# Second half's softplus steps on GpSimd, remainders of the output weights on VectorE

**Profiler page.** How to read it: one execution, slowest core, us unless ns; L and a number is a source line. 1 busy time by engine, 2 the same in 40 slices (tenths; PEclk the granted TensorE clock), 3 DMA queues, 4 the chain that set the end, 5 groups by cost and what they waited for, 6 DMA issues and landing times.

```text
span 549.4 us, 8816 instructions
## 1 busy us (share of the span) xinstructions
PE 529.0 (96%) x3278; PEld 463.3 (84%) x3278; DVE 451.1 (82%) x665; ACT 331.2 (60%) x522; POOL 96.3 (18%) x142
## 2 busy tenths in 40 slices
PE   7996998899999999999999999999999999999995
PEld 6883676676778999999999999999999989899984
DVE  4997579786688789977997899879978998988765
ACT  6785656656464655665457656654586566576642
POOL 5305515265320000000040000000500000140003
PEclk9999899999999999999999999999999999999998
DMA  8323011300120342233333212333332123323602
GB/s 256 112 95 116 0 58 39 115 2 0 77 78 1 116 154 81 111 116 116 116 116 107 81 51 109 116 116 116 115 115 78 54 92 146 112 85 112 210 2 76
DMA packets 12858, 51.71 MB, mean 94 GB/s; under 512 B 1680, under 2 KB 1680, under 8 KB 9744
## 3 DMA queue, kind: packets, MB, share of 16 engines
q1 hardware_dynamic: 12816, 51.16, 27.1%
HBM read 49.05 MB, written 2.10 MB: 93 GB/s over the span
## 4 chain that ended last, share of the span: by engine, by line
PE 85%; DVE 6%; issue 3%; ACT 2%; DMA 2%; POOL 1%; SPq 0%; POOLq 0%; ACTq 0%; DVEq 0%
PE bank L499 26%; PE bank L501 26%; PE bank L500 26%; DVE xbc L1288 3%; PE bank L506 2%; PE bank L612 1%; PE bank L616 1%; DMA down_raw<-in_firsts_w 1%; PE bank L602 1%; PE bank L622 1%; DMA resid<-in_x 1%; DVE pair_lo L1254 1%; ACT junk L869 1%; PE bank L592 1%; PE bank L598 1%
## 5 line engine op out<-in xcount | busy, mean ns | idle before, releaser
L499 PE MATMUL bank<-t_hi,pair_hi 128*128 128x256 f32 x276 | 78.1, 283 | 1.6 <-issue 0.9
L499 PE MATMUL bank<-act_hi,pair_hi 128*128 128x512 f32 (+1 forms) x204 | 73.0, 358 | 6.5 <-issue 3.7
L501 PE MATMUL bank<-t_hi,pair_lo 128*128 128x256 f32 x276 | 77.4, 281 | 0.0
L500 PE MATMUL bank<-t_lo,pair_hi 128*128 128x256 f32 x276 | 77.3, 280 | 0.0
L499 PE MATMUL bank<-down_hi,g_hl 128*128 128x512 f32 x196 | 76.9, 392 | 0.1
L501 PE MATMUL bank<-down_hi,g_hl 128*128 128x512 f32 x196 | 76.7, 392 | 0.0
L500 PE MATMUL bank<-down_lo,g_hl 128*128 128x512 f32 x196 | 76.6, 391 | 0.0
L501 PE MATMUL bank<-act_hi,pair_lo 128*128 128x512 f32 (+1 forms) x204 | 70.2, 344 | 0.0
L500 PE MATMUL bank<-act_lo,pair_hi 128*128 128x512 f32 (+1 forms) x204 | 70.0, 343 | 0.0
L1006 ACT ACTIVATE down_hi<-down_raw 128x1024 fp32r<-128x1024 f32 (+1 forms) x23 | 24.0, 1042 | 70.7 <-PE bank L501 70.7
L450 POOL TENSOR_SCALAR rstd<-mv 128x1 f32<-128x1 f32 x12 | 5.3, 445 | 303.5 <-DVE mv L1624 302.7
(11 more groups left out here) (201 smaller groups left out, 1341.2 us busy)
## 6 DMA issues: line engine op xcount, KB each, us to landing
raw<-in_units SPq DMA_DIRECT2D x24, 1024.0 KB, 4.8
down_raw<-in_downs SPq DMA_DIRECT2D x22, 512.0 KB, 3.3
pair_raw<-in_pairs SPq DMA_DIRECT2D x14, 512.0 KB, 3.5
resid<-in_x SPq DMA_DIRECT2D x8, 256.0 KB, 6.0
down_raw<-in_firsts_w SPq DMA_DIRECT2D x8, 256.0 KB, 4.6
out<-resid SPq DMA_DIRECT2D x8, 256.0 KB, 3.2
ln_b<-in_ln SPq DMA_DIRECT2D x1, 256.0 KB, 3.6
down_raw<-in_downs SPq DMA_DIRECT2D x1, 256.0 KB, 2.6
```

Source lines behind the costliest of these rows:

```text
L499: pe.matmul(dst, w_hi, m_hi, start=start, stop=False, skip_group_check=shared)
L500: pe.matmul(dst, w_hi, m_lo, start=False, stop=False, skip_group_check=shared)
L501: return pe.matmul(dst, w_lo, m_hi, start=False, stop=stop, skip_group_check=shared)
```

**Timings so far.**

- median of 3 runs: 548.27 us (547.78 to 549.82)
- the profiled execution's own time: 551.43 us
- its span: 549.4 us
- TensorE matmul busy: 529.0 us (96%)
- VectorE busy: 451.1 us (82%)
- ScalarE busy: 331.2 us (60%)
- GpSimd busy: 96.3 us (18%)
- chain that ended last, by engine: PE 85%, DVE 6%, issue 3%, ACT 2%, DMA 2%, POOL 1%

**Reference program.**

```python
zxbcdt = x @ w_in.T                      # x is normed
z, xs, Bs, Cs, dt = jnp.split(zxbcdt, ...)
xBC = silu(conv(...) + conv_b)
dt = jax.nn.softplus(dt + dt_bias)
A = -jnp.exp(A_log)
a = (dt * A)                             # in chunks of 128 tokens
cs = jnp.cumsum(a, axis=-1)
Ldec = jnp.where(tri, jnp.exp(cs[..., :, None] - cs[..., None, :]), 0.0)
att = (C B^T) * Ldec
Y = att @ (x * dt) + state term + D * x  # state handed from chunk to chunk
h = res + (Y * silu(z)) @ w_out.T
...
mlp = silu(h2 @ gate_w.T) * (h2 @ up_w.T) @ down_w.T
...                                      # layer norm, feed-forward layer, layer norm
```

**Modification.** The second half's softplus is computed by GpSimd, behind its work of step 1, in 24 steps: the reciprocal becomes a power of -0.5 multiplied in twice, and each multiply-add of the series is two instructions. The four remainders of the output weights go to VectorE, two ahead of the loop and two at the end of step 0. ScalarE's roundings of the third and fourth tile of output weights move from ahead of the loop to the end of step 0. The first half's softplus stays on VectorE.

```diff
 (GpSimd)
-            def out_weight_lo(v):
-                pool.wait_ge(dhi, v + 1)
-                pool.tensor_tensor(wo_lo[:, v, :], down_raw[:, v % 2, :], wo_hi[:, v, :].bitcast(F32), ALU.subtract)\
-                    .then_inc(dlo, 1)
+            def softplus_second():
+                done = [SOFT_DONE[0]]
+                def step(instruction):
+                    instruction.then_inc(soft, 1)
+                    done[0] += 1
+                    pool.wait_ge(soft, done[0])
+                v, e, t, p = (dv[:, i, :, :] for i in range(4))
+                dt, a = dt_c[:, 1, :, :], a_c[:, :, :]
+                hi, lo = a_hl[:, 1, :, 0, :], a_hl[:, 1, :, 1, :]
+                pool.wait_ge(dt_exp, 2)
+                step(pool.tensor_scalar(t, e, 2.0, None, ALU.add))
+                step(pool.tensor_tensor(t, t, half_neg[:, 0:1].rearrange("p (a b) -> p a b", a=1)
+                                        .to_broadcast([P, CPH, H]), ALU.pow))
+                step(pool.tensor_tensor(e, e, t, ALU.mult))
+                step(pool.tensor_tensor(e, e, t, ALU.mult))
+                step(pool.tensor_tensor(t, e, e, ALU.mult))
+                step(pool.tensor_scalar(p, t, 2.0 * ATANH[-1], 2.0 * ATANH[-2], ALU.mult, ALU.add))
+                for c in ATANH[-3::-1]:
+                    step(pool.tensor_tensor(p, p, t, ALU.mult))
+                    step(pool.tensor_scalar(p, p, 2.0 * c, None, ALU.add))
+                step(pool.tensor_tensor(p, p, e, ALU.mult))
+                step(pool.tensor_scalar(v, v, 0.0, None, ALU.max))
+                step(pool.tensor_tensor(dt, v, p, ALU.add))
+                step(pool.tensor_tensor(a, dt, per_head(neg_a[:, :]), ALU.mult))
+                step(pool.tensor_scalar(hi, a, 1.0, None, ALU.mult))
+                step(pool.tensor_tensor(lo, a, hi.bitcast(F32), ALU.subtract))
...
             tri_times_a(0)
-            out_weight_lo(0)
-            out_weight_lo(1)
             tri_times_a(1)
             decays(0)
-            out_weight_lo(2)
-            out_weight_lo(3)
             for it in range(NCH + 1):
                 if it + 2 < NCH:
                     tri_times_a(it + 2)
                 if it + 1 < NCH:
                     decays(it + 1)
...
+                if it == 1:
+                    softplus_second()
 (ScalarE)
             exps(0)
-            split_down(0, 2, wo_hi[:, 2, :])
-            split_down(0, 3, wo_hi[:, 3, :])
             leave_between(-1, 4)
...
                 if it + 2 < NCH:
                     bx_copy(it + 2)
+                if it == 0:
+                    split_down(0, 2, wo_hi[:, 2, :])
+                    split_down(0, 3, wo_hi[:, 3, :])
 (VectorE)
+            def out_weight_rest(v):
+                dve.wait_ge(dhi, v + 1)
+                dve.tensor_tensor(wo_lo[:, v, :], down_raw[:, v % 2, :], f32(wo_hi[:, v, :]), ALU.subtract)\
+                    .then_inc(dlo, 1)
...
             attention(0)
+            out_weight_rest(0)
+            out_weight_rest(1)
             for it in range(NCH):
...
                 if it == 1:
                     taps(1, 3)
-                    softplus(1)
                 tiles_rest(it, 1)
                 tiles_rest(it, 2)
                 tiles_rest(it, 3)
                 tiles_rest(it, 4)
+                if it == 0:
+                    out_weight_rest(2)
+                    out_weight_rest(3)
```

More of the change, by code:

```diff
@@ L54 @@
 A11, A12, A22, A21 = range(4)
-SOFT_STEPS = 16
+SOFT_DONE = [16, 16 + 24]
 BETWEEN = {(-1, 4): 0, (0, 0): 1, (0, 1): 2, (1, 0): 3, (1, 1): 4, (1, 2): 5,
@@ L403, in _ @@
                                ALU.mult).then_inc(diag_rdy, 1)
-            def out_weight_lo(v):
-                pool.wait_ge(dhi, v + 1)
-                pool.tensor_tensor(wo_lo[:, v, :], down_raw[:, v % 2, :], wo_hi[:, v, :].bitcast(F32), ALU.subtract)\
-                    .then_inc(dlo, 1)
             def tri_times_a(n):
                 half, c = divmod(n, CPH)
-                pool.wait_ge(soft, SOFT_STEPS * (half + 1))
+                pool.wait_ge(soft, SOFT_DONE[half])
                 wait(pool, e_ps, n)
@@ L421, in tri_times_a @@
                     ALU.mult).then_inc(r_rdy, 1)
+            def softplus_second():
[24 more added lines that the diff above has]
+                step(pool.tensor_tensor(lo, a, hi.bitcast(F32), ALU.subtract))
+                assert done[0] == SOFT_DONE[1]
             def decays(n):
@@ L1257, in pair_rest @@
                                   ALU.subtract).then_inc(plo, 1)
-            def down_rest(i, c, hi, lo):
-                dve.wait_ge(dhi, i * 2 + (c + 1))
-                dve.tensor_tensor(lo, down_raw[:, c % 2, :], f32(hi), ALU.subtract).then_inc(dlo, 1)
+            def out_weight_rest(v):
+                dve.wait_ge(dhi, v + 1)
+                dve.tensor_tensor(wo_lo[:, v, :], down_raw[:, v % 2, :], f32(wo_hi[:, v, :]), ALU.subtract)\
+                    .then_inc(dlo, 1)
             def x_norm(c):
@@ L1296, in dt_bias_sum @@
                     dve.wait_ge(rows_in, 16)
-                wait(dve, soft, SOFT_STEPS * half)
+                if half:
+                    dve.wait_ge(soft, SOFT_DONE[0])
                 v, e = dv[:, 0, :, :], dv[:, 1, :, :]
@@ L1304, in dt_bias_sum, with softplus_first @@
                     .then_inc(dt_sum, 1)
-            def softplus(half):
-                done = [SOFT_STEPS * half]
+            def softplus_first():
+                done, half = [0], 0
                 def step(instruction):
@@ L1329, in softplus @@
                 step(dve.tensor_tensor(a_hl[:, half, :, 1, :], a, f32(a_hl[:, half, :, 0, :]), ALU.subtract))
-                assert done[0] == SOFT_STEPS * (half + 1)
+                assert done[0] == SOFT_DONE[0]
             def attention(n):
@@ L1337, in attention @@
                 if c == 0:
-                    dve.wait_ge(soft, SOFT_STEPS * (half + 1))
+                    dve.wait_ge(soft, SOFT_DONE[half])
                 wait(dve, y_ps, n - 1)
@@ L1562, in _ @@
             pair_rest(0, 4)
-            softplus(0)
+            softplus_first()
             taps(0, 5)
```

**Effect.** Change in run time: +1.0%.

The changed kernel took 554.04 us (median of 4 runs, 553.22 to 554.88) against 548.02 us before: ratio 1.0104, 95% interval 1.0073 to 1.0135, slower by 1%. Beside other runs of before (549.39 us) it took 554.49 us: ratio 1.0088 (1.0071 to 1.0105). The difference is 5 to 6 us.

The account below looks back on a forecast made before the run. TensorE's own work sets the length, and what counts is where it stands idle. Terms: 548.3 - 4.1 + 0.4 + 5.1 + 1.4 = 551.1 us; predicted 551.0 us, range 546.0 to 555.5.

Parts of the forecast that it names:

- The main cause: New TensorE wait in the first layer: softplus steps queue on GpSimd, free at 85.8, so a bank frees 5.1 us later.
- The first gain: Before the second half's first projection: 2.7 us wait for the step-size row and 1.4 us low clock go, 4.1 us.
- the 0.4 us for the work in its new place: Cost of the output weights' roundings and remainders where they now stand, about 0.4 us off the 4.1 us gain.
- The length of GpSimd's steps: Softplus on GpSimd beside a busy VectorE: 23 steps at 0.45 us and a 1.06 us power, 11.4 us, to 97.2.
- The product of the triangular mask with the step sizes and the factors: On GpSimd behind the softplus: mask product (2.94 us) and to-end factors, together some 3.2 us.
- ScalarE's part: ScalarE's chain behind GpSimd's factors, from the scaled rows to the freed bank: 92.28 to 97.5, 5.3 us.
- The late start of the fourth projection: TensorE's fourth projection needs the freed bank and starts near 105.8 instead of 100.68, 5.1 us later.
- The idle time: TensorE stands idle some 8 us ahead of its fourth projection, waiting for the bank.
- The low clock: TensorE runs at a low clock behind the idle time ahead of its fourth projection, costing 1.4 us.
- The strongest case for the other side: GpSimd's steps every 0.28 us take about 7.5 us; the late bank costs 1.2 us, no low clock; 545.5 us.

**Why the prediction was right, and where its terms were off.**

The forecast was 551.0 us, in a range of 546.0 to 555.5, with slower by over 0.5% as the likeliest outcome (0.46). It came out slower, at 554.0 us, inside the range and 3 us above the point. The mechanism held; the sum was close in part by luck, as its terms show.

**The main cause.** The forecast was that the moved softplus steps would queue on GpSimd, free a PSUM bank late and so leave TensorE idle. So it was. GpSimd works through its list in order. The softplus was put at the end of its step 1, ahead of the small factors to the end of chunk 3, which don't depend on it but on which ScalarE waits. ScalarE then empties a PSUM bank that TensorE's fourth input projection of step 2 needs. So 13.5 us of tiny steps turned into a TensorE wait of 10.9 us with a low clock behind it. With the factors put ahead of the softplus and of the mask product behind it, and nothing else changed, that wait was gone and the kernel took 541.7 us instead of 554.0. The place ahead of the mask product alone is worth little of that: with the softplus on VectorE the same order brought 1.7 us at most (544.8 instead of 546.5). With only the softplus moved, and the output weights' work left where it was, it took 556.8 us beside 550.1 of before. Neither that GpSimd's steps are slow nor that they run beside VectorE makes the kernel slow by itself: with the factors ahead of them they took 13.4 us too.

**The first gain was forecast at 4.1 us less 0.4, and came out so in the medians.** The forecast was that the step-size row, a copy by ScalarE that TensorE's next projection waits for, no longer waits in ScalarE's list behind two weight roundings and their load. With only the output weights' roundings and remainders moved, the kernel took 546.5 us beside 550.1, ratio 0.9932, which is 3.7 us. In the trace of the changed kernel more was won at first, 5.9 us by 80 us: VectorE's filter taps no longer ran beside GpSimd's remainders (4.07 instead of 5.87 us), which the forecast left out. In the trace with only the weights' work moved, 1.6 us were lost again to a low clock behind a 2.23 us wait. So the match of 3.7 us with 3.7 us is in part luck. Of the 0.4 us for the work in its new place little shows: a wait of TensorE for VectorE grew from 0.2 to 0.5 us.

**The length of GpSimd's steps was mis-sized in one term.** The forecast was 23 steps at 0.45 us and a power of 1.06 us, 11.4 us. The 23 steps and their gaps took 10.2 us, 0.44 us each. The power took 3.37 us on 16 columns, where the forecast took over the time on one column, 1.06 us: 2.3 us too little. The steps were 0.32 us apart once VectorE was through its taps and a pair remainder, and 0.5 to 1.2 us beside them.

**The rest of the chain held, with smaller errors.** The product of the triangular mask with the step sizes and the factors were forecast at 3.2 us and took 2.2 us (94.12 to 96.17 and the gap ahead), since VectorE by then stood idle. ScalarE's part, from the scaled rows to the freed bank, was forecast at 5.3 us and took 5.3 us. The late start of the fourth projection was forecast at 5.1 us. In the trace it is 6.9 us: 101.65 against 100.68 less the 5.9 us won before. These 1.8 us are, about, 2.3 us of the power and 0.6 us of GpSimd's addition ahead of the steps (1.90 us instead of 1.29), less 1.0 us for the mask product and the factors and 0.2 us for the small steps. The idle time was forecast at some 8 us and was 10.9 us: besides the power, TensorE came to the wait sooner, since its 1.49 us wait for VectorE, behind the softplus steps, was gone.

**The low clock was forecast at 1.4 us.** It took 1.5 us in one trace of the changed kernel (six matmuls 0.43 us apart instead of 0.23) and 2.8 us in the other (twelve). The granted clock was 0.50 of full speed, the 1.2 GHz level, in the wait from 95 to 100 us.

By the two traces the sum is 6.9 + 1.5 - 5.9 = 2.5 us, near the 2.2 us between the spans and near the forecast's 2.8 us. That nearness is luck: the late start was forecast 1.8 us too small, and the first gain 2.2 us too small. The medians differ by 5 to 6 us. What lifts them is in part the longer low clock, 1.3 us more, where an execution has it. Besides, both profiled executions of before (549.4 and 548.7 us) were longer than its usual one (547 to 548 us). A likely reason is the load of the output weights. In both of them ScalarE waited for it over 2.5 us. With only the softplus moved, where the weights' work stands as before, it waited 0.72 us, TensorE had no wait for the step-size row, and 3.2 us were won by 80 us. That the usual execution of before is like this no trace shows, as none of a short one was taken; it stays open.

The strongest case for the other side, GpSimd's steps 0.28 us apart and a time of 545.5 us (its own terms add up to 545.8), did not come: such a pace (0.32 us) was there only from the eighth of the 24 steps on, and the power alone took 3.37 us.

The Trainium skill, GPSIMD Engine Reference, Key points, says that GpSimd shares its SBUF interfaces with VectorE, with contention for VectorE instructions that have two SBUF inputs. The traces agree: the first step took 0.71 us beside VectorE's taps, and steps of its kind took 0.25 us later. The Trainium skill, GPSIMD Engine Reference, Engine selection, gives GpSimd about twice VectorE's time for a two-input operation on a tile. The remainder of a weight tile agrees, 1.26 us at the least on GpSimd and 0.68 us on VectorE.

**What to carry to other kernels.**

When work moves to an engine that is mostly idle, look at what stands behind it in that engine's list and who waits for that: 13.5 us of steps with slack of their own held up a 0.2 us instruction, and putting that instruction first was worth 12.4 us by the medians. Freeing the busier engine did pay here, 3 to 4 us, but only once the order was right. And take the price of an operation from a row of the same width.

**What the runs showed of the hardware.**

- GpSimd's power took 0.55 to 1.06 us on 128x1 and 2.93 to 3.37 us on 128x16, while a multiply on 128x16 took 0.22 us when VectorE was quiet.
- Contention goes both ways. GpSimd's 128x16 multiplies took up to 0.71 us beside VectorE's filter taps and 1.07 us beside a pair remainder, against 0.22 us later. VectorE's remainder of a weight tile, 0.68 us alone, took up to 2.38 us with GpSimd's mask product beside it.
- Waits of TensorE of about the same length were followed by different clocks: behind the same 2.23 us wait it was full (1.00) in a trace of before and fell to 0.66 of a 5 us window in the trace with only the output weights' work moved.
- After waits of 10.87 and 10.84 us the low clock lasted for six matmuls in one execution and for twelve in another of the same kernel.
- The two 256 KB loads of the output weights, issued at the same place, took 5.6 and 5.4 us (median) to landing in the two traces of before and 3.6 us in the trace with only the softplus moved. ScalarE's wait for them was 2.75, 2.56 and 0.72 us.
